# Cross-attention on one core: another order of the work on all four engines, and fewer waits on TensorE

**Trace summary.** How to read it: one execution, slowest core, us unless ns; L and a number is a source line. 1 busy time by engine, 2 the same in 40 slices (tenths; PEclk the granted TensorE clock), 3 DMA queues, 4 the chain that set the end, 5 groups by cost and what they waited for, 6 DMA issues and landing times. The chain is left out here.

```text
span 1124.2 us, 32342 instructions
## 1 busy us (share of the span) xinstructions
PE 1005.5 (89%) x10648; PEld 874.1 (78%) x10649; DVE 774.9 (69%) x2305; ACT 630.2 (56%) x1373; POOL 659.2 (59%) x813
## 2 busy tenths in 40 slices
PE   5899999999999997798999728999999627999998
PEld 3689889999899986687788516788887526988997
DVE  7577667767767776655566589676666486777884
ACT  2476676666666661633555477566665364444541
POOL 2477777777777781344666417767777203655443
PEclk9899999999999998899999859999999767999999
DMA  5221122221222212890000511333333348656501
GB/s 163 67 66 58 61 63 72 76 65 56 61 71 65 78 52 55 217 373 29 4 0 1 93 73 30 51 49 56 49 52 50 94 155 260 145 124 180 130 6 10
DMA packets 68555, 94.40 MB, mean 84 GB/s; under 512 B 12764, under 2 KB 48048, under 8 KB 68496
## 3 DMA queue, kind: packets, MB, share of 16 engines
q1 hardware_dynamic: 52464, 73.02, 20.4%
q0 software_dynamic: 16032, 20.62, 11.2%
HBM read 73.68 MB, written 22.18 MB: 85 GB/s over the span
## 5 line engine op out<-in xcount | busy, mean ns | idle before, releaser
L1926 POOL DMA_INDIRECT e_x<-rows,source x71 | 76.7, 1081 | 99.5 <-ACTq L1763 34.4
L652 ACT ACTIVATE xa_pr<-xa_pr,xa_nm 128x257 f32<-128x257 f32 x256 | 109.6, 500 | 21.3 <-DVE xa_nm L701 21.3
L635 ACT ACTIVATE xa_kT<-xa_kvp,xw_bk 128x258 fp32r<-128x258 f32 x128 | 60.8, 476 | 91.3 <-PE xa_kvp L465 83.9
L694 DVE TENSOR_SCALAR_CACHE_REDUCE xa_pr<-xa_sc 128x257 f32<-128x257 f32 x256 | 98.1, 422 | 13.2 <-PE xa_sc L490 7.7
L1937 POOL DMA_INDIRECT out_x<-e_y,target x32 | 54.2, 1694 | 73.7 <-DVE e_y L2724 61.6
L1931 POOL DMA_INDIRECT base<-e_y,place x39 | 72.8, 1867 | 36.4 <-DVE e_y L2214 23.7
L2561 PE MATMUL e_hb<-e_xTs,e_w1s 128*128 128x512 f32 x384 | 91.2, 398 | 1.9 <-issue 1.9
L2615 ACT ACTIVATE e_h<-e_hb,rc_F_b 128x512 f32<-128x512 f32 x64 | 44.0, 688 | 87.0 <-PE e_hb L2561 87.0
L597 POOL TENSOR_TENSOR xa_ol<-xa_om,xa_tl 128x256 f32<-128x256 f32 x64 | 46.7, 729 | 74.3 <-DVE xa_rinv L724 74.2
L2577 PE MATMUL e_yb<-e_w2s,e_hTs 128*128 128x256 f32 x768 | 89.1, 277 | 0.0
L705 DVE TENSOR_SCALAR xa_pT<-xa_ptp 128x512 f32<-128x512 f32 x128 | 87.5, 684 | 1.3 <-PE xa_ptp L500 1.1
(11 more groups left out here) (365 smaller groups left out, 2943.3 us busy)
## 6 DMA issues: line engine op xcount, KB each, us to landing
e_w<-in_F_W SPq DMA_DIRECT2D x16, 1024.0 KB, 8.7
w<-in_W SPq DMA_DIRECT2D x24, 512.0 KB, 9.6
xa_ctx<-in_ctxT SPq DMA_DIRECT2D x32, 257.0 KB, 3.1
xa_ctx<-in_ctxT SPq DMA_DIRECT2D x64, 128.5 KB, 3.1
xa_vb<-vlx SPq DMA_DIRECT2D x64, 128.0 KB
rows<-xs_oT SPq DMA_DIRECT2D x4, 516.0 KB, 9.7
xs_oT<-in_x SPq DMA_DIRECT2D x4, 512.0 KB, 5.7
base<-xs_oT SPq DMA_DIRECT2D x4, 512.0 KB, 3.2
```

Of the source, the lines that this page charges most:

```text
L652: act.activation(pr[:, par, g, :], pr[:, par, g, :], ACT.Exp, bias=nm[:, par, g:g + 1], scale=-1.0).then_inc(exp_ready, 1)
L694: dve.tensor_scalar(pr[:, par, g, :], sc[:, g, 0:S], CLAMP, None, ALU.min, ALU.min, accum_out=mx[:, par, g:g + 1]).then_inc(clip_ready, 1)
L1926: return pool.indirect_dma_start(out=out, out_offset=None, in_=rows, in_offset=bass.IndirectOffsetOnAxis(ap=index, axis=0))
```

**Timings so far.**

| what | number |
|---|---|
| time, median of three runs | 1126.13 us (1125.68 to 1127.5) |
| the profiled execution: its time, its span | 1125.93 us, 1124.2 us |
| busy over the whole span: PE, DVE, ACT, POOL | 1005.5, 774.9, 630.2, 659.2 us |
| busy from 200 to 260 us, of 60: PE, DVE, ACT, POOL | 59.52, 42.56, 40.59, 45.39 us |
| granted TensorE clock from 200 to 260 us | 1.00 |
| first half of the values (line 512) begins, in two steps that follow each other | 200.90 and 206.83 us |
| waits from 100 to 430 us: DVE line 714 for PE line 512 | 85.2 us in 56 |
| waits from 100 to 430 us: PE line 500 for DVE line 705 | 1.8 us in 2 |

**Reference program.**

```python
q = (query @ Wq + bq).reshape(B, Nq, H, D).transpose(0, 2, 1, 3)
k = (key_value @ Wk + bk).reshape(B, Nkv, H, D).transpose(0, 2, 1, 3)
v = (key_value @ Wv + bv).reshape(B, Nkv, H, D).transpose(0, 2, 1, 3)
attn = jnp.einsum('bhqd,bhkd->bhqk', q, k) * scale
attn = jnp.clip(attn, -CLAMP, CLAMP)
attn = jax.nn.softmax(attn, axis=-1)
x = jnp.einsum('bhqk,bhkd->bqhd', attn, v).reshape(B, Nq, Cq)
return x @ Wo + bo
```

**Modification.** On TensorE the second half of the values follows the first at once. The projection of v moves from between the two halves of the values to between the two turns. The projection of k is cut in two: the second half for batch b+1 stands right behind the scores, and the first half for batch b+2 between v and the second turn. VectorE, ScalarE and GpSimd are put in a matching order, with the context's split a step further ahead. TensorE has fewer waits: those on `kh_ready` ahead of `kl_ready`, on `ch_ready` ahead of `cr_ready`, one on `total_ready` and three ahead of the values are left out. The arithmetic is the same.

```diff
--- before.py
+++ after.py
@@ -447,25 +447,21 @@
         def _(pe):
             pe.wait_ge(w.loaded, w.total)
 
-            def project_k(b, par):
-                pe.wait_ge(ch_ready, b * 2 + 2)
-                pe.wait_ge(cr_ready, b + 1)
+            def project_k(b, par, h):
+                if h == 0:
+                    pe.wait_ge(cr_ready, b + 1)
+                    pe.wait_ge(kl_ready, b * 2)
+                else:
+                    pe.wait_ge(v_ready, b)
                 high, rest = cs[:, par, 0], cs[:, par, 1]
-                for h in range(2):
-                    if h == 0:
-                        pe.wait_ge(kh_ready, b * 2)
-                        pe.wait_ge(kl_ready, b * 2)
-                    else:
-                        pe.wait_ge(v_ready, b)
-                    out, c = kvp[:, (par + h) % 2, 0:SE], slice(P * h, P * h + P)
-                    pe.matmul(out, wks[:, 0, c], high[:, 0, :], start=True, stop=False)
-                    pe.matmul(out, wks[:, 0, c], rest[:, 0, :], start=False, stop=False)
-                    pe.matmul(out, wks[:, 1, c], high[:, 0, :], start=False, stop=False)
-                    pe.matmul(out, wks[:, 2, c], high[:, 1, :], start=False, stop=False)
-                    pe.matmul(out, wks[:, 3, c], rest[:, 1, :], start=False, stop=True).then_inc(kp_ready, 1)
+                out, c = kvp[:, (par + h) % 2, 0:SE], slice(P * h, P * h + P)
+                pe.matmul(out, wks[:, 0, c], high[:, 0, :], start=True, stop=False)
+                pe.matmul(out, wks[:, 0, c], rest[:, 0, :], start=False, stop=False)
+                pe.matmul(out, wks[:, 1, c], high[:, 0, :], start=False, stop=False)
+                pe.matmul(out, wks[:, 2, c], high[:, 1, :], start=False, stop=False)
+                pe.matmul(out, wks[:, 3, c], rest[:, 1, :], start=False, stop=True).then_inc(kp_ready, 1)
 
             def project_v(b, par):
-                pe.wait_ge(kh_ready, b * 2 + 1)
                 pe.wait_ge(kl_ready, b * 2 + 1)
                 for t in range(2):
                     out = kvp[:, par, D * t:D * t + D]
@@ -480,7 +476,6 @@
             def scores(b, par):
                 pe.wait_ge(q_ready, b * 2 + 2)
                 for h in range(2):
-                    pe.wait_ge(kh_ready, b * 2 + h + 1)
                     pe.wait_ge(kl_ready, b * 2 + h + 1)
                     if not (static(b) and b == 0):
                         pe.wait_ge(clip_ready, b * 4 + (2 * h - 2))
@@ -501,10 +496,6 @@
                 mm.then_inc(ptp_ready, 1)
 
             def values(b, par, vs, h):
-                if h == 0:
-                    pe.wait_ge(v_ready, b + 1)
-                    pe.wait_ge(om_ready, b)
-                    pe.wait_ge(total_ready, b)
                 pe.wait_ge(pT_ready, b * 2 + (h + 1))
                 for g in (2 * h, 2 * h + 1):
                     for t in range(2):
@@ -517,7 +508,6 @@
 
             def turn_output(b, par):
                 pe.wait_ge(on_ready, b + 1)
-                pe.wait_ge(total_ready, b + 1)
                 pe.wait_ge(oT_stored, b)
                 for h in range(2):
                     for c in (0, 64):
@@ -527,28 +517,31 @@
 
             def step(b, par, slot):
                 scores(b, par)
+                if not static(b) or b < B - 1:
+                    project_k(b + 1, 1 - par, 1)
                 if not static(b) or b >= 1:
                     turn(b - 1, 1 - par, 0)
                 if not static(b) or b < B - 1:
-                    project_k(b + 1, 1 - par)
+                    project_v(b + 1, 1 - par)
+                if not static(b) or b < B - 2:
+                    project_k(b + 2, par, 0)
                 if not static(b) or b >= 1:
                     turn(b - 1, 1 - par, 1)
                 if not static(b) or b >= 2:
                     turn_output(b - 2, par)
                 if not static(b) or b >= 1:
                     values(b - 1, 1 - par, (2 * slot + par + 3) % 4, 0)
-                if not static(b) or b < B - 1:
-                    project_v(b + 1, 1 - par)
-                if not static(b) or b >= 1:
                     values(b - 1, 1 - par, (2 * slot + par + 3) % 4, 1)
 
             pe.wait_ge(wh_ready, 6)
             pe.wait_ge(wl_ready, 4)
             pe.wait_ge(rows_zeroed, 2)
-            project_k(0, 0)
+            project_k(0, 0, 0)
+            project_k(0, 0, 1)
             pe.matmul(ptp[0:B, 0:D], cl[:, 0, :], wv[:, 0, :], start=True, stop=False)
             pe.matmul(ptp[0:B, 0:D], cl[0:64, 1, :], wv[0:64, 1, :], start=False, stop=True).then_inc(vlp_ready, 1)
             project_v(0, 0)
+            project_k(1, 1, 0)
             run_steps(pe, step, 0, B)
             turn(B - 1, 1, 0)
             turn(B - 1, 1, 1)
@@ -601,6 +594,8 @@
                 pool.tensor_tensor(groups(on[:]), groups(ol[:]), spread(rinv[:, par, :]), ALU.mult).then_inc(on_ready, 1)
 
             def step(b, par, slot):
+                if not static(b) or b < B - 2:
+                    rest_of_context(pool, o, b + 2, par, 1 - slot)
                 if not static(b) or b >= 2:
                     normalise(b - 2, par)
                 if not static(b) or b >= 1:
@@ -610,8 +605,6 @@
                 if not static(b) or b >= 1:
                     last_probability(b - 1, 1 - par)
                     last_value(b - 1, 1 - par, (2 * slot + par + 3) % 4)
-                if not static(b) or b < B - 2:
-                    rest_of_context(pool, o, b + 2, par, 1 - slot)
                 if static(b):
                     c = b if b < 4 else b - B + 8
                     x = xs[:, T // 8 * c:T // 8 * c + T // 8, :]
@@ -660,19 +653,21 @@
                                kvp[:, par, :].rearrange("p (n c) -> p n c", c=32), ACT.Copy).then_inc(v_ready, 1)
 
             def step(b, par, slot):
+                if not static(b) or b < B - 1:
+                    high_k(b + 1, 1 - par, 1)
+                    store_v(b + 1, 1 - par, (2 * slot + par + 1) % 4)
                 if not static(b) or b < B - 2:
-                    high_context(b + 2, par, 1 - slot)
-                if not static(b) or b < B - 1:
-                    high_k(b + 1, 1 - par, 0)
-                    high_k(b + 1, 1 - par, 1)
+                    high_k(b + 2, par, 0)
+                if not static(b) or b < B - 3:
+                    high_context(b + 3, 1 - par, 1 - slot if par == 0 else slot)
                 exponentials(b, par)
-                if not static(b) or b < B - 1:
-                    store_v(b + 1, 1 - par, (2 * slot + par + 1) % 4)
 
             act.wait_ge(ones_ready, 4)
             high_k(0, 0, 0)
             high_k(0, 0, 1)
             store_v(0, 0, 0)
+            high_k(1, 1, 0)
+            high_context(2, 0, 1)
             run_steps(act, step, 0, B)
 
         @block.vector
@@ -735,24 +730,25 @@
                     mask_output(b - 2, par)
                     invert(b - 2, par)
                 clip(b, par, 0)
+                clip(b, par, 1)
                 if not static(b) or b >= 3:
                     store_output(b - 3)
+                if not static(b) or b < B - 1:
+                    rest_k(b + 1, 1 - par, 1)
                 if not static(b) or b >= 1:
                     store_probabilities(b - 1, 1 - par, 0)
-                clip(b, par, 1)
-                if not static(b) or b < B - 1:
-                    rest_k(b + 1, 1 - par, 0)
                 bounds(b, par)
                 if not static(b) or b >= 1:
                     store_probabilities(b - 1, 1 - par, 1)
-                if not static(b) or b < B - 1:
-                    rest_k(b + 1, 1 - par, 1)
+                if not static(b) or b < B - 2:
+                    rest_k(b + 2, par, 0)
 
             rest_k(0, 0, 0)
             rest_k(0, 0, 1)
             dve.wait_ge(vlp_ready, 1)
             dve.tensor_tensor(vl[:], ptp[0:B, 0:D].unsqueeze(1).to_broadcast([B, 4, D]), maskj[:],
                               ALU.mult).then_inc(vl_ready, 1)
+            rest_k(1, 1, 0)
             run_steps(dve, step, 0, B)
             mask_output(B - 2, 0)
             invert(B - 2, 0)
```

**Estimate beforehand.** The prediction took TensorE to bound the cross-attention; 0.19 us saved less a 0.07 us wait gave 0.12 us in about 63 steps, 7.6 us, to 1118.5 us. Range: 1109 to 1125 us, 8 times in 10.

**Effect.** The edit hardly moved the run time (-0.46%).

The changed kernel took 1121.93 us (median of 6 runs, 1121.44 to 1122.96); the kernel before took 1127.49 us beside it. The ratio is 0.9954, with a 95% interval from 0.9941 to 0.9966: faster by 0.5%, about 5.6 us by the medians.

A forecast was written before the change was run, and what follows sets the result against it.

The forecast's parts named there:

- two terms: In each cross-attention step on TensorE: 0.19 us saved by two fewer array switches, 0.07 us lost to a new wait.
- a saving of 0.12 us in each of about 63 steps: Cross-attention on TensorE: 0.19 us less 0.07 us a step, 7.6 us in all, giving 1118.5 us.
- Two switches save 0.19 us a step: TensorE, between values and v: removing two whole/part array switches saves about 0.10 and 0.09 us a step.
- A new wait of about 0.07 us: TensorE ahead of the second values: they now need VectorE's copy of the second turn, costing about 0.07 us a step.
- 1.4 to 1.5 us from the turn's start to the copied data: Second turn 0.60 us, VectorE's copy 0.69 us, two handovers estimated at 0.1 to 0.2 us, before second values can begin.
- 1.35 us of TensorE's own way: TensorE from the second turn's start to the second values: 0.78 us to the first values, some 0.57 us for them.
- That wait, not the waits left out, sets the step: TensorE's step is set by the new wait for the second turn's copy; waits left out may give a few hundredths.

**Why the prediction was right, with two terms too small.**

The prediction said 1118.5 us, from a saving of 0.12 us in each of about 63 steps. Measured were 1121.93 us, a ratio of 0.9954 (0.9941 to 0.9966) to the kernel before: by the medians 5.6 us of the 7.6 us forecast. The mean step fell from 5.990 to 5.871 us: 0.119 us. The sum a step came out, but both of its terms were too small, and their errors cancelled. That was luck, though most of it has one reason: the same 0.10 us was missing from the saving and from the wait.

**The main cause, in one sentence.** Joining the two halves of the values, which use 64 columns of the array at a time, and moving v, which uses the whole array, beside other whole-array work saved TensorE two switches between part and whole use in each step, and over half of that (0.155 of 0.266 us a step) was lost again, since the second half of the values now waits for VectorE's copy of the turn that stands just ahead of it. Both sides were measured on the changed kernel. One extra small product took 1120.78 us behind the second turn, where the whole array is in use, and 1140.43 us between the two halves of the values: 19.7 us for two switches a step. With the copy cut in two, so that its first half releases the values sooner, the kernel took 1113.54 us: about 8 us that the wait had cost.

**"Two switches save 0.19 us a step": right in mechanism, too small.** The terms were 0.10 us for the slow first product of v behind the values and 0.09 us for the values behind v. The step with the extra product between the values was 0.289 us longer than with the same product behind the second turn. What was left out is paid ahead of the switch: the first half of the values takes 0.467 us when the second half follows without a wait, and 0.568 us when whole-array work follows. That 0.10 us looked like work of the values. In the real order, the values and v together took 0.568 + 1.382 + 0.589 us before, and 1.035 + 1.266 us without the wait: 0.238 us less. The rest of TensorE's order gave 0.03 us more, as the first turn, no longer behind the scores, takes 0.056 us less and k, cut in two, some 0.03 us more.

The Trainium skill, "TensorEngine Tiling (Array Packing)", section Key Properties, says that a change of the tiling mode drains TensorE. By that rule joining part uses gains time, and the runs agree, with 0.29 us for a pair of switches in this kernel.

**"A new wait of about 0.07 us": right in mechanism, too small by half.** The estimate set 1.4 to 1.5 us from the turn's start to the copied data against 1.35 us of TensorE's own way. The first time was about right: in the changed kernel the second values begin 1.38 us behind the turn (0.53 + 0.25 + 0.60 us). The second was wrong, by the same 0.10 us: 0.57 us for the first values was read where v followed, with the switch in it, and is 0.467 us here. So TensorE is there after about 1.25 us and waits 0.13 us, since the copy sets when the second values begin, however early TensorE is, and the products behind the wait run some 0.02 us slower. The values' block took 1.190 us with the wait and 1.035 us without: 0.155 us a step. A second run bears it out: an extra product of 0.141 us behind the second turn left the mean step at 5.872 us, since it only filled the wait.

**"That wait, not the waits left out, sets the step": right.** With the implied waits put back the kernel took 1124.13 us (ratio 0.9971, 0.9957 to 0.9986). In its trace the step is 0.022 us longer, all of it in every fourth step, at the edge of the loop; in the other steps TensorE's groups agree within 0.006 us. So in the trace 0.097 of the 0.119 us a step do not need the waits left out. The 0.022 us make 1.4 us of the 2.2 us by which the medians differ; as the intervals overlap, the price of these waits stays uncertain. The new order on VectorE, ScalarE and GpSimd was not tried by itself.

**The sum a step.** TensorE's groups of a step add up to 5.936 us before and to 5.670 us with the copy in halves, so without the wait 0.266 us are saved. The kernel with the whole copy takes 0.169 us more than that, 0.155 us of it in the values. This leaves 0.097 us; the edge of the loop, where every fourth step is longer, gives the other 0.02 us.

**From the step to the whole.** The prediction took all of the 63 steps alike, and the first ones are not. The last product of the output's turn began at 430.44 us before and at 423.86 us after, 6.6 us sooner, where 63 steps of 0.119 us give 7.5 us. The ninth step began 0.5 us later than before (90.21 against 89.70 us, by the starts of the scores), where eight steps would have made it 1.0 us sooner; from there on the steps and the way from the last scores to the end gave what was expected and 0.6 us more. The loss is even larger against the first scores, which began 1.9 us sooner (39.78 against 41.63 us). The largest part lies in the second step, which took 9.29 us where it took 5.90 us before, and 7.8 to 9.6 us in the four further kernels with the new order. There TensorE stood idle for 1.7 us ahead of the first turn, for exponentials that came behind a table load of 1.28 us on ScalarE; behind that idle time its granted clock was 0.50, the lower of its two levels (1.2 of 2.4 GHz), from 48 to 50 us, and 0.68 from 50 to 52 us, and the products of v ran 0.21 us apart in place of 0.12 us. The kernel before has the same table load, at 45.04 us, but no wait of TensorE for the exponentials in the list of waits from 40 to 100 us. No run took this apart, so why the new order meets it there stays open. The timeline of the changed kernel:

```profile
45.05 1.28 ACT L645 ACT_TABLE_LOAD   x1
...
47.31 0.66 PE L495 MATMUL xa_ptp<-xw_c_ident,xa_pr 128*128 128x128 f32 x4 [1.72 <-ACT xa_pr L645]
...
47.96 0.42 PE L470 MATMUL xa_kvp<-xa_wvs,xa_cs 128*128 128x256 f32 x1
...
48.18 0.42 PE L471 MATMUL xa_kvp<-xa_wvs,xa_cs 128*128 128x256 f32 x1
```

The rest of the program took 693.8 us in the profiled execution before and 696.3 us after, and 692.5 to 694.4 us in the four others with the same code there, so that its last microseconds move from one execution to the next; the span of the one profile after (1120.2 us against 1124.2 us) shows less of the gain than the medians do.

**What to carry to other kernels.**

Count the switches between whole and part uses of the array in each step and put the part uses side by side; but price a switch from the start of the last group in the old mode, not only from the first product in the new one, since part of it is paid before. What stood between two dependent pieces had also hidden a handover: before joining them, measure producer to consumer against what is left between, at the pace that the joined work will have. Where the consumer reads the result in parts, let the producer release it in parts.

**What the runs showed that was not expected.**

- A wait of 0.13 us on TensorE in every step appeared in no list of waits: the instructions are shown 0.22 us long and start 0.03 us apart, so a late start is covered by the shown end of the one before. It showed only in the starts, and in the length of the merged row (1.26 us against 1.10 us). The Trainium skill, "Perfetto Trace Analysis", section "Tensor Engine Instruction (MATMUL, LD_WEIGHTS)", says that TensorE's end times are estimated and not observed; the trace agrees with that here.
- A product of 0.141 us cost nothing at all in one place (1120.78 us against 1121.93 us) and 0.29 us a step more in another.
- With the copy in halves part of the gain went at the edge of the loop: over its neighbours, the step with the edge took some 0.2 us more in the kernel before, 0.13 us in the changed kernel and some 0.34 us (6.01 against 5.67 us) with the copy in halves.
